# Visit list by TensorE products in a free PSUM bank, and thirteen of the 25 counts of two ranked lists by ScalarE

**Profile.** One profiled execution on the slowest core, in us unless ns is written; L12 is line 12 of the kernel. 1 busy time (PEld: TensorE's weight loads), 2 busy tenths in 40 slices (PEclk: granted clock), 3 DMA queues, 4 the chain that ended last, 5 costly groups with the idle time before them and its releaser, 6 DMA issues. The chain is left out here.

```text
span 5501.0 us, 84992 instructions
## 1 busy us (share of the span) xinstructions
PE 3942.5 (72%) x18024; PEld 2652.8 (48%) x18027; DVE 3168.2 (58%) x8386; ACT 1085.0 (20%) x2852; POOL 3381.7 (61%) x3285
## 2 busy tenths in 40 slices
PE   5976777999477877875766788988988544444453
PEld 5852223999444444443555344444454344444442
DVE  7959876925266766666676444344222555555565
ACT  4610112000022222222000322222100022222221
POOL 0068888877677777774100377477477277777773
PEclk7569888999788988997898899999999755555555
DMA  4321234776377777775454677877777633333332
GB/s 126 105 58 37 73 97 119 260 249 229 101 203 222 214 221 221 216 226 161 124 146 133 234 246 246 271 245 247 268 243 244 167 88 88 88 88 88 86 92 55
DMA packets 566990, 911.04 MB, mean 166 GB/s; under 512 B 100595, under 2 KB 405000, under 8 KB 528212
## 3 DMA queue, kind: packets, MB, share of 16 engines
q1 hardware_dynamic: 459774, 739.83, 42.1%
q0 software_dynamic: 104512, 164.92, 12.7%
q10 hardware_dynamic: 2448, 3.41, 0.2%
HBM read 676.67 MB, written 231.18 MB: 165 GB/s over the span
## 5 line engine op out<-in xcount | busy, mean ns | idle before, releaser
L3140 POOL DMA_INDIRECT l_gathered<-l_table,l_st x816 | 792.3, 971 | 823.6 <-issue 806.9
L435 POOL DMA_INDIRECT by_src<-src_rec,src_pos x784 | 962.4, 1228 | 482.2 <-DVEq L344 243.7
L2121 POOL DMA_INDIRECT l_edges_by_src<-l_q,src_i x807 | 772.8, 958 | 340.1 <-issue 221.7
L2121 POOL DMA_INDIRECT l_edges_by_src<-l_by_src,src_i x809 | 787.5, 973 | 264.6 <-issue 224.7
L3224 PE MATMUL psum<-l_blocks,l_rows 128*128 128x512 f32 (+1 forms) x2016 | 836.9, 563 | 2.3 <-ACT l_rows L3151 2.3
L2217 PE MATMUL psum<-l_rows,l_edges_hot_t 128*128 x1632 | 442.9, 453 | 538.0 <-DVE l_scores L3295 517.5
L2006 PE MATMUL psum<-pair_hot_weight,pair_hot_dst 128*128 128x512 f32 x1200 | 619.7, 657 | 198.7 <-DVE pair_hot_dst L1996 183.0
L2217 PEld LDWEIGHTS psum<-l_rows,l_edges_hot_t 128*128 128x128 f32 x1632 | 378.9, 330 | 610.4 <-issue 610.4
L3175 DVE TENSOR_SCALAR l_hot<-iota,l_loc,l_weight 128x128 f32<-128x128 f32 x816 | 231.2, 360 | 650.7 <-PE psum L3235 634.0
L3224 PEld LDWEIGHTS psum<-l_blocks,l_rows 128*128 128x128 f32 x2016 | 364.1, 197 | 359.5 <-issue 354.7
L2006 PEld LDWEIGHTS psum<-pair_hot_weight,pair_hot_dst 128*128 128x128 f32 x1200 | 230.2, 207 | 435.8 <-issue 430.4
(11 more groups left out here) (571 smaller groups left out, 5463.6 us busy)
## 6 DMA issues: line engine op xcount, KB each, us to landing
l_blocks<-pair_blocks SPq DMA_DIRECT2D x216, 1024.0 KB
l_counts<-counts SPq DMA_DIRECT2D x67, 1600.0 KB
pair_blocks<-pair_block SPq DMA_DIRECT2D x75, 1024.0 KB
l_edges_loc<-loc_by_tile SPq DMA_DIRECT2D x416, 128.0 KB, 3.0
l_rows<-l_edges_by_src SPq DMA_DIRECT2D x204, 256.0 KB
l_sum_rows<-l_rows SPq DMA_DIRECT2D x204, 256.0 KB, 2.6
counts<-count_rows SPq DMA_DIRECT2D x25, 1600.0 KB, 7.6
attr_space<-in_edge_attr SPq DMA_DIRECT2D x14, 1568.0 KB
```

The costliest lines, as they stand in the source:

```text
L435: pool.indirect_dma_start(table, bass.IndirectOffsetOnAxis(ap=pos[:, e:e + 1], axis=0), rec[:, e, :], None).then_inc(s_out[g % R], 16)
L2121: pool.indirect_dma_start(a[:, r, g, :], None, table_src, bass.IndirectOffsetOnAxis(ap=k.src_i[:, n * G + g:n * G + g + 1], axis=0))\
L3140: pool.indirect_dma_start(sent[:, p, g, :], None, by_type, bass.IndirectOffsetOnAxis(ap=st[:, p, g:g + 1], axis=0))\
```

**Old kernel.**

| What | us |
|---|---|
| median of 3 runs | 5522.83 |
| profiled execution, its own time | 5502.77 |
| its span | 5501.0 |
| TensorE, VectorE, ScalarE, GpSimd busy | 3942.5, 3168.2, 1085.0, 3381.7 |
| L435, 784 sends on GpSimd: busy; idle before them | 962.4; 482.2 |
| L2864, the products of L0: 3750 records | 425.5 |
| L326 and L395, 25 scans in each list | 46.3 each |

**Computes.**

```python
h = relu(layernorm(x)); x = x + L0(h, src, dst)      # degree-scaled filter, three rounds
h = relu(layernorm(x)); x = x + L1(h, edge_index)    # graph attention, 8 heads
h = relu(layernorm(x)); x = x + L2(h, ...)           # 4 edge types, three convolutions
h = relu(layernorm(x)); x = x + L3(h, ...)           # attention with edge terms
# L0: scaled = feat * deg**-0.5; agg = segment_sum(scaled[src], dst)
#     feat = feat - agg * deg**-0.5; h = h + THETA[k] * feat      for k = 1, 2, 3
```

**Patch.** Two things change together. First, VectorE counts only windows 0 to 11 of each list. For the other 13 ScalarE makes 15 sums of `relu(b - key)`, three after each of five chunks of edge terms, and two short VectorE instructions take the second differences of them as counts. The chunk numbers at which sums, hits and the products on the counts stand in the streams are moved. Second, `visits` has no loop over windows: TensorE transposes the 14 blocks of tiles, multiplies two comparison masks by constant matrices for the window numbers, and multiplies the turned blocks by 0/1 pick matrices for the shifted tiles. These 12 fills of PSUM bank 7 stand behind the first 12 of the 25 windows of L0's first round, and VectorE reads each before the next.

```diff
-PAIR_SUMS, LIGHT_SUMS = 10, 50
-PAIR_HITS, LIGHT_HITS = 8, 50
+PAIR_SUMS, LIGHT_SUMS = 6, 42
+PAIR_BELOW, LIGHT_BELOW = 0, 36
+PAIR_HITS, LIGHT_HITS = 5, 41
+BY_VECTOR = 12
+BELOW = W - BY_VECTOR + 2
...
     def make(self, act, b):
         if b == 0:
             act.wait_ge(self.s_key, 1)
+            act.wait_ge(self.below.s_sum, BELOW)
...
+class BelowSums:
+
+
+
+    def __init__(self, k, ctx, tag, key, far, before=None):
+        self.k, self.key, self.far, self.before = k, key, far, before
+        self.sums = k.sb(ctx, f"{tag}_below", [P, BELOW])
+        self.tmp = k.sb(ctx, f"{tag}_below_tmp", [P, W - BY_VECTOR])
+        self.s_key, self.s_sum = k.sem(f"{tag}_keys_kept"), k.sem(f"{tag}_sums_below")
+
+    def make(self, act, i):
+        if i == 0:
+            act.wait_ge(self.s_key, 1)
+            if self.before is not None:
+                act.wait_ge(self.before.s_hit, W)
+        if i >= 2:
+            act.wait_ge(self.s_sum, i - 1)
+        b = BY_VECTOR - 1 + i
+        act.activation(self.far[:, i % 2, :], self.key, ACT.Relu, bias=self.k.iota[:, b:b + 1], scale=-1.0,
+                       accum_out=self.sums[:, i:i + 1]).then_inc(self.s_sum, 1)
+
+    def counts(self, v, step, count):
+        n = W - BY_VECTOR
+        v.wait_ge(self.s_sum, BELOW)
+        step(v.scalar_tensor_tensor(self.tmp[:, :], self.sums[:, 1:1 + n], -2.0, self.sums[:, 0:n],
+                                    ALU.mult, ALU.add))
+        step(v.tensor_tensor(count[:, BY_VECTOR:W], self.tmp[:, :], self.sums[:, 2:2 + n], ALU.add))
...
-        with v.Fori(0, buckets) as b:
+        with v.Fori(0, buckets if below is None else BY_VECTOR) as b:
             v.wait_ge(s_count, b + 1)
             v.tensor_scalar((hit if made is None else rank)[:, :], key, k.iota[:, bass.ds(b, 1)], None, ALU.is_equal,
                             ALU.add, accum_out=count[:, bass.ds(b, 1)]).then_inc(s_count, 1)
+        if below is not None:
+            below.counts(v, step, count)
+            v.wait_ge(s_count, BY_VECTOR + 1)
+            v.sem_inc(s_count, 1)
...
-        with v.Fori(0, W) as b:
+        v.sem_inc(below.s_key, 1)
+        with v.Fori(0, BY_VECTOR) as b:
             v.wait_ge(s_tail, b + 1)
             v.tensor_scalar(rank, light_key, k.iota[:, bass.ds(b, 1)], None, ALU.is_equal,
                             ALU.add, accum_out=tail[:, bass.ds(b, 1)]).then_inc(s_tail, 1)
+        below.counts(v, step, tail)
+        v.wait_ge(s_tail, BY_VECTOR + 1)
+        v.sem_inc(s_tail, 1)
...
-        pe.wait_ge(s_tail, W + 1)
+        pe.wait_ge(s_tail, BY_VECTOR + 2)
...
+            for sums, at in ((pair_below, PAIR_BELOW), (light_below, LIGHT_BELOW)):
+                for i in range(3 * (c - at), 3 * (c - at) + 3):
+                    if 0 <= i < BELOW:
+                        sums.make(act, i)
             for made, at in ((pair_hits, PAIR_HITS), (light_hits, LIGHT_HITS)):
                 if 0 <= c - at < W:
                     made.make(act, c - at)
...
-def visits(k, ctx, tiles):
-
-
-
+def visits(k, ctx, tiles, room):
+    C7 = TILE_COLS // P
+    REACH = P + W - 1
+    per = PSUM_BANK // P
+    halves = ((0, PSUM_BANK), (PSUM_BANK, T))
+    turns = [range(a, min(a + per, 2 * C7)) for a in range(0, 2 * C7, per)]
+    fills = len(turns) + 8
...
+    turned = cut(2 * TILE_COLS)
+    pick = cut(C7 * REACH).rearrange("p (c n) -> p c n", n=REACH)
+    past = cut(2 * T).rearrange("p (f t) -> p f t", f=2)
+    behind_first = cut(P)
...
+    def block(f, j):
+        return turned[:, (f * C7 + j) * P:(f * C7 + j + 1) * P]
+
+    def fill(pe, i):
+        bank = k.ps[7]
+        if i:
+            pe.wait_ge(s_read, i)
+        if i < len(turns):
+            for q, n in enumerate(turns[i]):
+                ins = pe.transpose(bank[:, q * P:(q + 1) * P], tiles[:, n // C7, n % C7 * P:(n % C7 + 1) * P],
+                                   k.ident[:, :])
+        else:
+            what, h = divmod(i - len(turns), 2)
+            a, b = halves[h]
+            if what < 2:
+                pe.wait_ge(s_past, 2 + what)
+                ins = pe.matmul(bank[:, 0:b - a], (behind_first if what == 0 else k.ones)[0:W, :],
+                                past[0:W, what, a:b], start=True, stop=True)
+            else:
+                pe.wait_ge(s_pick, C7)
+                for j in range(a // P, -(-b // P)):
+                    n = min(P, b - j * P)
+                    last = (j + 1) * P >= b
+                    ins = pe.matmul(bank[:, j * P - a:j * P - a + n], block(what - 2, j), pick[:, j, 0:n],
+                                    start=j * P == a, stop=last and j == 0)
+                    if j > 0:
+                        ins = pe.matmul(bank[:, j * P - a:j * P - a + W - 1], block(what - 2, j - 1),
+                                        pick[:, j - 1, P:REACH], start=False, stop=last)
+        ins.then_inc(s_full, 1)
 
     def vector(v):
         step = Chain(v, s_v)
+        v.tensor_scalar(behind_first, k.pid[:, 0:1].to_broadcast([P, P]), 0.0, None, ALU.is_gt).then_inc(s_past, 1)
         step(v.memset(win[:, :], 1.0))
         step(v.tensor_tensor_scan(tile_no[:, :], win[:, :], win[:, :], -1.0, ALU.mult, ALU.add))
         step(v.tensor_tensor(from_b[:, :], k.first_dst[:, :], k.iota[:, 0:W + 1], ALU.add))
-        v.memset(win[:, :], 0.0).then_inc(s_win, 1)
-        v.memset(win_src[:, :], -1.0).then_inc(s_ws, 1)
-        v.tensor_copy(node[:, 0, :], tiles[:, 0, 0:T]).then_inc(s_src, 1)
-        v.tensor_copy(node[:, 1, :], tiles[:, 1, 0:T]).then_inc(s_dst, 1)
-        for b in range(1, W):
-            mask = past[:, b % 2, :]
-            if b >= 3:
-                v.wait_ge(s_src, b - 1)
-                v.wait_ge(s_dst, b - 1)
-            v.tensor_scalar(mask, tile_no[:, :], from_b[:, b:b + 1], None, ALU.is_ge).then_inc(s_past, 1)
-            v.wait_ge(s_win, b)
-            v.scalar_tensor_tensor(win[:, :], tile_no[:, :], from_b[:, b:b + 1], win[:, :], ALU.is_ge, ALU.add)\
-                .then_inc(s_win, 1)
-            v.wait_ge(s_ws, b)
-            v.scalar_tensor_tensor(win_src[:, :], tile_no[:, :], k.start_src[:, b - 1:b], win_src[:, :],
-                                   ALU.is_ge, ALU.add).then_inc(s_ws, 1)
-            v.wait_ge(s_past, b)
-            for f, s in ((0, s_src), (1, s_dst)):
-                v.wait_ge(s, b)
-                v.nop(nofuse=True)
-                v.copy_predicated(node[:, f, b:T], mask[:, b:T].bitcast(I32), tiles[:, f, 0:T - b]).then_inc(s, 1)
-        v.wait_ge(s_ws, W)
-        step(v.scalar_tensor_tensor(win_src[:, :], tile_no[:, :], k.start_src[:, W - 1:W], win_src[:, :],
-                                    ALU.is_ge, ALU.add))
-        for s in (s_win, s_src, s_dst):
-            v.wait_ge(s, W)
+        step(v.tensor_tensor(corner[:, 0, :], from_b[:, 0:W], k.ident[:, 0:W], ALU.mult))
+        step(v.tensor_tensor(corner[:, 1, :], k.start_src[:, 0:W], k.ident[:, 0:W], ALU.mult))
+        step(v.tensor_reduce(column[:, :], corner[:, :, :], AXX, ALU.add))
+        for what in range(2):
+            v.tensor_scalar(past[:, what, :], tile_no[:, :], column[:, what:what + 1], None, ALU.is_ge)\
+                .then_inc(s_past, 1)
+        for i in range(fills):
+            v.wait_ge(s_full, i + 1)
+            if i < len(turns):
+                n, a = len(turns[i]) * P, turns[i][0] * P
+                v.tensor_copy(turned[:, a:a + n], k.ps[7][:, 0:n]).then_inc(s_read, 1)
+                continue
+            what, h = divmod(i - len(turns), 2)
+            a, b = halves[h]
+            if what == 1:
+                v.tensor_scalar(win_src[:, a:b], k.ps[7][:, 0:b - a], -1.0, None, ALU.add).then_inc(s_read, 1)
+            else:
+                to = win[:, a:b] if what == 0 else node[:, what - 2, a:b]
+                v.tensor_copy(to, k.ps[7][:, 0:b - a]).then_inc(s_read, 1)
+            if what == 0 and h == 1:
+                v.wait_ge(s_read, i + 1)
+                v.wait_ge(s_past, 3)
+                step(v.tensor_tensor(tile_no[:, :], tile_no[:, :], win[:, :], ALU.subtract))
+                for j in range(C7):
+                    n = min(REACH, T - j * P)
+                    v.tensor_scalar(pick[:, j, 0:n], tile_no[:, j * P:j * P + n], float(j * P), k.pid[:, 0:1],
+                                    ALU.subtract, ALU.is_equal).then_inc(s_pick, 1)
+        v.wait_ge(s_read, fills)
...
+                if r == 0 and n < visit["fills"]:
+                    visit["fill"](pe, n)
+                if r == 0 and n == visit["fills"]:
+                    pe.wait_ge(visit["read"], visit["fills"])
```

More of the change, by code:

```diff
@@ L243, in __init__ @@
     def __init__(self, k, tag, key, bufs, far):
-        self.k, self.key, self.hit, self.far, self.s_pick = k, key, bufs[:, 0, :], far, None
+        self.k, self.key, self.hit, self.far, self.s_pick, self.below = k, key, bufs[:, 0, :], far, None, None
         self.bufs = (bufs[:, 0, :], bufs[:, 1, :])
@@ L257, in make @@
```

(40 more changed lines are left out.)

**After the run.** Faster: a run takes 1.1% less time than it did.

The changed kernel takes 5468.16 us (median of 4 runs, 5466.98 to 5471.43); the kernel before, with one more run than above, 5528.94 us (4 runs, 5512.48 to 5542.5). The ratio is 0.9886, 95% interval 0.9863 to 0.9910: about 61 us faster. The profiled execution took 5468.54 us, with a span of 5466.7 us.

A forecast was written before the change was run, and what follows sets the result against it. GpSimd's sends bound the block; 15 and 37 us earlier, they end near 1445. Then TensorE's path decides, near 1473; with 14 us allowed, the next block starts near 1487 instead of 1515, gaining 28: 5495 us, range 5470 to 5520.

The forecast's parts named there:

- A gain of 28 us: End of the first block: the next block starts near 1487 us instead of 1515.
- The path over TensorE: End of the first block: TensorE decides after the change, its last product near 1473 us, with 7 and 10 us added.
- What ended the block: First block before the change: GpSimd's sends end it, with TensorE's path 40 us ahead of them.
- 36 lost sends: Visits: 59 sends took 120 us where the free pace allows 95; most of the difference returns, about 37 us.
- near 1445: End of GpSimd's path in the first block after the change, about 52 us earlier than before.
- The start of the sends: Ranking: VectorE loses 31 us of counts; half is counted on, so sends start about 15 us earlier.
- The chunks of edge terms: TensorE's path: these become slower with the change, estimated at 7 us.
- The fills of PSUM bank 7: TensorE's path: about 90 records at 0.113 us each, 10 us.
- That nothing behind that block changes: Rest of the kernel after the first block: claimed unchanged.

The follow-up runs named there:

- the second trace of the changed kernel: The changed kernel, unaltered, run again on the same chip as the visit list by products alone: 5480.67 us, ratio to the kernel before 0.9876.

**Why the prediction was right about what ended the block and wrong in its size.**

**The main cause.** In the kernel before, the first block ends when GpSimd's 784 indirect sends are through; TensorE, VectorE and ScalarE are done earlier (TensorE's last product starts at 1455.3 us, the last send at 1495.9). The change starts the sends 24 us earlier (272 instead of 296 us, because VectorE's ranking is shorter) and stops VectorE from holding them up while the visit list is made: 94 sends instead of 59 get through in the same 120 us. The second is the larger part. With the visit list by products alone the kernel took 5470.0 us against 5521.0 of the kernel before beside it; with the counts by ScalarE alone 5499.1 us; on another chip 5551.5 us before, 5499.4 us with the visit list alone and 5480.7 us with both. That the sends end the block before the change was tried directly: 20 us of products that nobody reads, added to TensorE's stream, left the kernel before where it was (ratio 0.9998, 0.9981 to 1.0016).

**What failed.** A gain of 28 us was forecast; the medians show 61. Two steps of the forecast account for most of it. The path over TensorE, which was to decide after the change, was put 12 us too late (the last product near 1473 us instead of the measured 1461.0). And the gain was read from one execution of the kernel before that was faster than all its timed runs, then taken off their median: the profiled executions differ by 34.3 us, the medians by 61.

**What ended the block, and what the change does to it: right, and near in time partly by luck.** The prediction took GpSimd's sends for the end of the block, and VectorE's visit list for what slows them. It counted 36 lost sends in the 120 us of the visits and took about 37 us for them; 35 came back (59 to 94), 44 us at the free pace of 1.26 us, a send of 0.96 and 0.30 to the next. With the 23.9 us by which the sends start earlier that is 68 us, where 52 were forecast. But beside VectorE's one-hot masks, with which the edges between blocks of nodes are counted, 20 fewer sends got through in the trace of the changed kernel, 25 us at the same pace, and no term of the sum stood for that. So the last send came at 1449.3 us, where "near 1445" was forecast, because errors of opposite sign met. The sends in the same 500 us of the count stage, in the kernel before, then in the kernel after:

```profile
396.00:896.00 500.00, 413.16 (x286) 0.86 0.28 70
```

```profile
396.00:896.00 500.00, 419.25 (x266) 0.85 0.27 70
```

**The start of the sends: right in sign, too small.** It was put at 15 us, half of the 31 us that VectorE loses, on the ground that ScalarE's sums last longer than VectorE's 12 counts. They do, but little, at 0.93 us from one sum to the next: the trace of VectorE in the first list of the changed kernel shows a wait of 3.63 us for the last sum, and a TensorE product later than needed.

```profile
73.54 1.03 DVE L423 TENSOR_SCALAR_CACHE_REDUCE sort_src_rank<-light_key,iota 128x784 f32<-128x784 f32 x1 [0.17 <-DVE sort_src_rank L423]
74.50 0.08 DVE L423 DVE_READ_ACCUMULATOR sort_src_rank<-light_key,iota  x1
78.22 0.17 DVE L288 SCALAR_TENSOR_TENSOR pair_below_tmp<-pair_below 128x13 f32<-128x13 f32 x1 [3.63 <-ACT key_distances L282]
...
81.24 0.35 DVE L429 SCALAR_TENSOR_TENSOR pair_first_window<-psum,pair_window,before 128x128 f32<-128x128 f32 x1 [2.64 <-PE psum L463]
...
82.59 1.85 DVE L438 TENSOR_TENSOR_SCAN sort_src_rank<-tile_rows_f,pair_base,hits_by_scalar 128x784 f32<-128x784 f32 x1
```

The first scan of the first list starts at 82.59 instead of 93.00, that of the second at 189.66 instead of 213.57: 10.4 and 13.5 us, 23.9 together.

**TensorE's path, which was to decide after the change with a last product near 1473 us: sized wrong, by 12 us.** Its last product came at 1461.0, only 5.7 us later than before, where 17 us were charged. Three terms make that up. The chunks of edge terms, charged with 7 us for the copies and sums that ScalarE puts between them, cost 0.4: the product that follows the last of them starts at 345.64 instead of 345.28, in these rows of TensorE (the kernel before first, then the kernel after).

```profile
345.28 0.61 PE L1114 MATMUL psum<-first_tile_pick,ones 128*128 128x26 f32 x2
```

```profile
345.64 0.61 PE L1157 MATMUL psum<-first_tile_pick,ones 128*128 128x26 f32 x2
...
988.95 8.25 PE L2965 MATMUL psum<-l_scaled,l_counts 128*128 128x128 f32 x50 [1.90 <-ACT l_scaled L2893]
997.03 0.60 PE L1515 MATMUL psum<-ident,edge_tiles 128*128 128x128 f32 x4
997.47 5.75 PE L2965 MATMUL psum<-l_scaled,l_counts 128*128 128x128 f32 x50
1003.05 0.60 PE L1515 MATMUL psum<-ident,edge_tiles 128*128 128x128 f32 x4
...
1020.99 1.12 PE L1522 MATMUL psum<-slot_room 25*128 25x512 f32 x2
1022.04 5.85 PE L2965 MATMUL psum<-l_scaled,l_counts 128*128 128x128 f32 x50
```

The fills of PSUM bank 7, charged with 10 us, cost about 11: from the start of L0's products to the block's last product it is 472.1 us (988.95 to 1461.02) instead of 460.9 (994.49 to 1455.34), and the rows show no wait around them. The other traces without added products agree: 458 to 459 us with the loop of VectorE, 468 to 471 with the fills. The third term was not in the sum at all: the count stage between the two was 5.9 us shorter. In this trace 20 fewer sends got through beside its one-hots, and sends that get through cost VectorE time, too (2.33 us instead of 1.95 for eight one-hots, in the rows of the last section). That this made all of the 5.9 us is not shown: in the nine traces of this document L0 starts earliest, at 985 us, where 242 and 246 got through, and late, at 994 and 997 us, where 286 and 276 did. But it is no strict order: in the second trace of the changed kernel L0 started at 994.2 us with 258 sends through.

**The gain was taken from one trace and the time from other runs.** The gain of 28 us was worked out from a profiled execution of 5502.8 us and taken off a median of 5522.8. Part of the difference between the two is the sends: three traces of kernels whose sends start and are held up alike, the kernel before twice and with the added products, had 286, 269 and 242 sends through by 896 us and the last one at 1495.9, 1512.2 and 1547.9. The first, from which the forecast was made, was a lucky draw, and in the usual run there was more for the change to take back. The traces of before and after differ by 39.8 us at the gather and 34.3 us in the span; the timed medians by 61.

**That nothing behind that block changes: open within some microseconds.** From the first gather of the next block to the end it was 3985.9 us before and 3991.4 us after. The other seven traces lie between 3978.7 and 3985.5 us, with and without parts of the change, so the 5.5 us are not put down to it.

**What stays open.** The 35 sends that came back are 44 us at the free pace, and the visit list alone measured 51 and 52 us. The rest is of the size by which the sends beside the one-hots vary from trace to trace; one or two traces of a kernel can't say whether it is that. Which end decides after the change isn't the same in all runs: in one trace TensorE's (the gather 14.3 us behind its last product, 26.0 behind the last send), in another both meet (14.4 and 19.4). With 20 us of products that nobody reads added to the changed kernel too, its ratio to the kernel before was 0.9871, against 0.9886 and 0.9876 without them; an end set by TensorE alone would have added about 0.0036. In that trace the sends were late as well, the last one at 1476.0 us. So "then TensorE's path decides" holds for one trace, not for all.

**What to carry to other kernels.**

When a block ends with GpSimd's indirect DMAs, count how many of them get through in each stretch: VectorE work that is hidden beside TensorE can still be on the path, as it was here, because it holds those sends up. Here VectorE was busy for 119.1 of the 120 us of the visits before and for 19.1 of the same 120 us after. Giving that work to TensorE, which was busy throughout and took 11 us longer for it, brought 51 and 52 us; letting the sends start 24 us earlier brought 22 us alone and 19 on top of it. Before a gain is taken off a median, look whether the profiled execution stands for it; one whose time lies under all timed runs does not.

**What the runs showed of the hardware that was not expected.**

**VectorE's instructions and GpSimd's sends hold each other up, and not all kinds alike.** GpSimd and VectorE in the kernel before, beside the visits:

```profile
1005.94 1.60 POOL L435 DMA_INDIRECT by_src<-src_rec,src_pos  x1 [0.30 <-issue]
1007.85 1.59 POOL L435 DMA_INDIRECT by_src<-src_rec,src_pos  x1 [0.31 <-issue]
1009.74 1.24 POOL L435 DMA_INDIRECT by_src<-src_rec,src_pos  x1 [0.30 <-issue]
1011.28 2.58 POOL L435 DMA_INDIRECT by_src<-src_rec,src_pos  x1 [0.30 <-issue]
```

```profile
1005.65 1.05 DVE L1458 SCALAR_TENSOR_TENSOR win_src<-visit_number,start_src,win_src 128x816 f32<-128x816 f32 x1
1006.62 2.02 DVE L1464 COPY_PREDICATED visit_nodes<-visit_past,edge_tiles 128x815 f32<-128x815 int32 x2
1008.54 0.63 DVE L1453 TENSOR_SCALAR visit_past<-visit_number,visit_starts 128x816 f32<-128x816 f32 x1
1009.08 1.06 DVE L1455 SCALAR_TENSOR_TENSOR visit_window<-visit_number,visit_starts,visit_window 128x816 f32<-128x816 f32 x1
1010.06 1.06 DVE L1458 SCALAR_TENSOR_TENSOR win_src<-visit_number,start_src,win_src 128x816 f32<-128x816 f32 x1
1011.04 2.02 DVE L1464 COPY_PREDICATED visit_nodes<-visit_past,edge_tiles 128x814 f32<-128x814 int32 x2
```

A free send takes 0.96 us. The one beside the two additions (scalar-tensor-tensor) at 1009.08 us takes 1.24. The one that begins beside an addition and runs into the first of two predicated copies takes 1.60, the one that meets the second copy and the tensor-scalar of 0.63 us behind it 1.59, and the one that meets two copies and the next tensor-scalar 2.58. That is more than 0.96 and 0.63 together, so the tensor-scalar is not all that holds it, and the send of 1.60 has no tensor-scalar beside it. Only the send of 1.24 has one kind of instruction alone beside it, so what a copy or a tensor-scalar costs by itself is not shown. From 1009.74 us on, two sends get through in the 4.4 us of a window of the visits, where the free pace would allow 3.5. The Trainium skill, page "SBUF — State Buffer", section "Who interferes with whom", says that VectorE and GpSimd share a pair of ports, that copies, casts and tensor-scalars can contend for it in VectorE's two-port modes, and that whichever of the two issues first has it for the whole instruction while the other is blocked. The sends of 1.59 and 2.58 us, which both end 0.27 us behind the tensor-scalar, fit that.

**The two engines fall into step.** In the count stage both run loops of fixed length, and the traces show two patterns that last for many rounds. GpSimd in the kernel before, then in the kernel after:

```profile
439.14 1.72 POOL L435 DMA_INDIRECT by_src<-src_rec,src_pos  x1 [0.30 <-issue]
441.16 1.05 POOL L435 DMA_INDIRECT by_src<-src_rec,src_pos  x1 [0.30 <-issue]
442.52 1.72 POOL L435 DMA_INDIRECT by_src<-src_rec,src_pos  x1 [0.30 <-issue]
```

```profile
444.94 2.70 POOL L478 DMA_INDIRECT by_src<-src_rec,src_pos  x1 [0.30 <-issue]
447.94 2.70 POOL L478 DMA_INDIRECT by_src<-src_rec,src_pos  x1 [0.31 <-issue]
```

Two sends in 3.38 us there, one in 3.00 us here; VectorE's eight one-hots take 2.33 us beside the first pattern and 1.95 beside the second. How often the slow pattern comes goes with how many sends get through: between 396 and 896 us 42 sends took 2.6 us or more in the trace with 286 sends, 64 in the one with 266 and 90 in the one with 242. It goes with the time of the kernel before, too: where its median was 5521.0 us, the traces taken beside it have 269 to 276 sends through, at 5551.5 us 252 and 258, and at 5552.9 us 242 and 246; at 5528.9 us it is 286, the execution that was faster than the timed runs, and 266. What makes a run fall into the one or the other pattern is not shown.
